# Layer 1's softmax denominators: from ScalarE's accumulator to products with a block of ones on TensorE

## The edit

In layer 1 alone, the exponentials are written without the accumulator. Behind the sixteen products of a row's weighted sums come sixteen more on the same turned exponentials, with blocks of a constant tile instead of the values; the constant has eight ones in each head's place, so that each head's sum lands on all 8 rows of that head, in the second 128 columns of the same bank. VectorE inverts these 128x128 values straight from PSUM ahead of the scaling. The small reciprocal, the spread, the product that turned it and its eviction are gone in layer 1. Turned exponentials are now evicted two groups by VectorE and two by ScalarE in each row. GpSimd fills the constant once.

```diff
@@ -240,6 +240,7 @@
         xh, xl = sb(mem, "xn_T_high", [D, 2, CT], F32R), sb(mem, "xn_T_low", [D, 2, CT], F32R)
     kop = sb(top, "k_operand", [128, RING, PAIRS, 2, CK], BF16)
     vx = sb(top, "v_spread", [S2, 2, 4 * 128])
+    ones_x = sb(top, "ones_spread", [S2, 4 * 32])
     lg = sb(top, "r_logits", [S, CB, E])
     mx8 = sb(top, "r_top", [S, CB, E])
     ix8 = sb(top, "r_index", [S, CB, E], U32)
@@ -264,9 +265,10 @@
 
             self.neg = buf("neg_rows", [S, 2, CB, S2], BF16) if l == 0 else neg1
             self.shift = buf("shift", [S, 2, H])
-            self.den = buf("den", [S, 2, H])
-            self.inv = buf("inverse", [S, 2, H])
-            self.invs = buf("inverse_spread", [S, 2, H, DH])
+            if l == 0:
+                self.den = buf("den", [S, 2, H])
+                self.inv = buf("inverse", [S, 2, H])
+                self.invs = buf("inverse_spread", [S, 2, H, DH])
             self.rden = buf("inverse_rows", [128, 2, S])
             self.expS = buf("exp", [S, RING_E, 4, S2])
             self.oT = buf("o_T", [128, RING_O, S])
@@ -326,7 +328,7 @@
 
 
     ld_first, ld_w, ld_rows = sem("ld_first"), sem("ld_w"), sems("ld_rows", 2)
-    const, kop_zero, spread0 = sem("const"), sem("kop_zero"), sem("spread0")
+    const, kop_zero, spread0, ones_done = sem("const"), sem("kop_zero"), sem("spread0"), sem("ones_spread")
     spare_in = sem("spare_rows")
     cols_done, tanh_done, bo_done, run0 = sem("cols"), sem("tanh"), sem("bo"), sem("r_run0")
     ln_stats, ln_aggr, ln_pow, ln_rstd = sems("ln_stats", 2), sems("ln_aggr", 2), sems("ln_pow", 2), sems("ln_rstd", 2)
@@ -377,10 +379,10 @@
         l, (u, r) = G // (4 * B), divmod(G % (4 * B), 4)
         if l == 0:
             on.wait_ge(taken_v, G + 1)
-        elif r < 3:
-            on.wait_ge(taken_v, 4 * B + 3 * u + r + 1)
+        elif r % 2 == 0:
+            on.wait_ge(taken_v, 4 * B + 2 * u + r // 2 + 1)
         else:
-            on.wait_ge(taken_a, u + 1)
+            on.wait_ge(taken_a, 2 * u + r // 2 + 1)
 
     def ln_slot(who, n):
         return 0 if who == 0 else 1 + n % 2
@@ -479,7 +481,7 @@
 
         def weighted_sums(l, i):
             U, k2 = l * B + i, i % 2
-            sums = ps[:, BANK_AV, 0:S]
+            sums, dens = ps[:, BANK_AV, 0:S], ps[:, BANK_AV, S:2 * S]
             for r in range(4):
                 wait_taken(on, 4 * U + r)
             on.wait_ge(v_spread, U + 1)
@@ -488,6 +490,11 @@
                 for j in range(4):
                     h, rows = 4 * j + g, slice(32 * j, 32 * j + 32)
                     ins = pe.matmul(sums[rows], vx[:, k2, h * 32:(h + 1) * 32], atts[l].expT[:, k2, h, :], start=(g == 0), stop=(g == 3), skip_group_check=True)
+            if l == 1:
+                on.wait_ge(ones_done, 2)
+                for g in range(4):
+                    for j in range(4):
+                        ins = pe.matmul(dens[32 * j:32 * j + 32], ones_x[:, g * 32:(g + 1) * 32], atts[l].expT[:, k2, 4 * j + g, :], start=(g == 0), stop=(g == 3), skip_group_check=True)
             ins.then_inc(av, 1)
 
         def turn_inverse(l, i):
@@ -553,7 +560,7 @@
                     scores(l, i, r)
                 if 0 <= s - LAG_TURN < 4 * B:
                     turn_exps(l, *divmod(s - LAG_TURN, 4))
-                if (s - LAG_ROWS) % 4 == 0 and 0 <= s - LAG_ROWS < 4 * B:
+                if l == 0 and (s - LAG_ROWS) % 4 == 0 and 0 <= s - LAG_ROWS < 4 * B:
                     turn_inverse(l, (s - LAG_ROWS) // 4)
                 if (s - LAG_SUM) % 4 == 0 and 0 <= s - LAG_SUM < 4 * B:
                     weighted_sums(l, (s - LAG_SUM) // 4)
@@ -707,11 +714,15 @@
             G = 4 * U + r
             on.wait_ge(row_max, G + 1)
             on.wait_ge(turned, G - RING_E + 1)
-            on.wait_ge(inverse, U - 1)
+            if l == 0:
+                on.wait_ge(inverse, U - 1)
             for u in range(4):
                 h = 4 * r + u
-                ins = act.activation(atts[l].expS[:, G % RING_E, u, :], ps[:, S_BANKS[G % 3], u * S2:(u + 1) * S2], ACT.Exp,
-                                     bias=atts[l].shift[:, i % 2, h:h + 1], accum_out=atts[l].den[:, i % 2, h:h + 1])
+                dst, src, bias = atts[l].expS[:, G % RING_E, u, :], ps[:, S_BANKS[G % 3], u * S2:(u + 1) * S2], atts[l].shift[:, i % 2, h:h + 1]
+                if l == 0:
+                    ins = act.activation(dst, src, ACT.Exp, bias=bias, accum_out=att0.den[:, i % 2, h:h + 1])
+                else:
+                    ins = act.activation(dst, src, ACT.Exp, bias=bias)
             ins.then_inc(exp_done, 1)
 
         def take_exps(l, i, r):
@@ -727,7 +738,7 @@
             act.copy(atts[l].rden[:, i % 2, :], ps[:, bank_of[("i", U)], 0:S]).then_inc(inv_rows, 1)
 
         def early(l, s):
-            if (s - LAG_ROWS) % 4 == 1 and 0 < s - LAG_ROWS < 4 * B:
+            if l == 0 and (s - LAG_ROWS) % 4 == 1 and 0 < s - LAG_ROWS < 4 * B:
                 take_inverse(l, (s - LAG_ROWS) // 4)
             for P in range(1, NCH + 2):
                 o, C, at = s - start_slot(l, P), l * NCH + P, prep_at(l, P)
@@ -769,7 +780,7 @@
             for s in range(SLOTS_MAIN):
                 i, r = divmod(s, 4)
                 early(l, s)
-                if l == 1 and r == (LAG_TURN + 3) % 4 and 0 <= s - LAG_TURN < 4 * B:
+                if l == 1 and (s - LAG_TURN) % 2 == 1 and 0 <= s - LAG_TURN < 4 * B:
                     take_exps(l, *divmod(s - LAG_TURN, 4))
                 if i < B:
                     exps(l, i, r)
@@ -901,6 +912,11 @@
             on.wait_ge(inverse, U + 1)
             on.wait_ge(inv_T, U - 1)
             dve.tensor_copy(atts[l].invs[:, i % 2], atts[l].inv[:, i % 2, :].rearrange("p (h o) -> p h o", o=1).broadcast_to([S, H, DH])).then_inc(inv_spread, 1)
+
+        def invert_sums(i):
+            on.wait_ge(av, B + i + 1)
+            on.wait_ge(o_T, B + i - 1)
+            dve.reciprocal(att1.rden[:, i % 2, :], ps[:, BANK_AV, S:2 * S]).then_inc(inv_rows, 1)
 
         def scale(l, i):
             U = l * B + i
@@ -1077,11 +1093,13 @@
                 early(l, s)
                 if i < B:
                     maxima(l, i, r)
-                if (s - LAG_INV) % 4 == 0 and 0 <= s - LAG_INV < 4 * B:
+                if l == 0 and (s - LAG_INV) % 4 == 0 and 0 <= s - LAG_INV < 4 * B:
                     invert(l, (s - LAG_INV) // 4)
-                if 0 <= s - LAG_TURN < 4 * B and (l == 0 or (s - LAG_TURN) % 4 < 3):
+                if l == 1 and (s - LAG_O) % 4 == 0 and 0 <= s - LAG_O < 4 * B:
+                    invert_sums((s - LAG_O) // 4)
+                if 0 <= s - LAG_TURN < 4 * B and (l == 0 or (s - LAG_TURN) % 2 == 0):
                     take_exps(l, *divmod(s - LAG_TURN, 4))
-                if (s - LAG_INV) % 4 == 0 and 0 <= s - LAG_INV < 4 * B:
+                if l == 0 and (s - LAG_INV) % 4 == 0 and 0 <= s - LAG_INV < 4 * B:
                     spread_inverse(l, (s - LAG_INV) // 4)
                 if (s - LAG_O) % 4 == 0 and 0 <= s - LAG_O < 4 * B:
                     scale(l, (s - LAG_O) // 4)
@@ -1406,6 +1424,10 @@
         clear_ring(0)
         clear_ring(1)
         pool.memset(vx[:], 0.0).then_inc(spread0, 1)
+        pool.memset(ones_x[:], 0.0).then_inc(ones_done, 1)
+        on.wait_ge(ones_done, 1)
+        ones_at = ones_x[:, :]
+        pool.memset(bass.AP(ones_at.tensor, ones_at.offset, [list(ones_at.ap[0]), [40, 4], [1, DH]]), 1.0).then_inc(ones_done, 1)
         left0(1, 0)
         part1(1, 0)
         powers(0, 0)
```

## The computation

```python
def _L1_xattn_ref(q, k, v, mask, w_q, b_q, w_k, b_k, w_v, b_v, w_o, b_o):
    ...
    scores = jnp.einsum('bhqd,bhkd->bhqk', qp, kp) / jnp.sqrt(jnp.float32(D_K))
    scores = jnp.where(mask, NEG, scores)
    attn = jax.nn.softmax(scores, axis=-1)
    out = jnp.einsum('bhqk,bhkd->bhqd', attn, vp)
    out = out.transpose(0, 2, 1, 3).reshape(q.shape[0], -1, D_MODEL)
    return out @ w_o.T + b_o
```

## The kernel as it stood

| | before |
|---|---|
| median of 3 runs | 993.99 us |
| lowest, highest | 986.24, 997.7 us |
| profiled execution, its time | 997.35 us |
| profiled execution, its span | 995.5 us |
| granted TensorE clock, mean | 0.918 |
| busy: TensorE, VectorE, ScalarE, GpSimd | 793.3, 660.9, 607.6, 601.5 us |
| mean of one, 560 to 780 us: eviction of turned exponentials, VectorE (L892), ScalarE (L721) | 681, 668 ns |
| the same: reciprocal of 128x16 (L897), spread of it (L903), eviction of the turned inverses (L727), turning it (L497, two matmuls, at 707.84 us) | 243, 484, 336, 390 ns |
| reciprocal of 128x4 (L984, at 707.35 us) | 180 ns |

### Profiler output for the unedited kernel

How to read it: one execution, slowest core, us unless ns; L and a number is a source line. 1 busy time by engine, 2 the same in 40 slices (tenths; PEclk the granted TensorE clock), 3 DMA queues, 4 the chain that set the end, 5 groups by cost and what they waited for, 6 DMA issues and landing times.

```text
span 995.5 us, 20448 instructions
## 1 busy us (share of the span) xinstructions
PE 793.3 (80%) x6552; PEld 629.7 (63%) x6552; DVE 660.9 (66%) x1882; ACT 607.6 (61%) x2578; POOL 601.5 (60%) x960
## 2 busy tenths in 40 slices
PE   2268989888973399998855767788887689999997
PEld 1145666666753399997544555566665478888885
DVE  1257899999963143454774778998897676666664
ACT  1367888888950254444755776799997453444442
POOL 6363777888687302031766788866432658777775
PEclk9679999999985599999778798999998999999998
DMA  6949697646336123224346267465400000000000
GB/s 166 235 102 276 160 258 208 154 125 134 88 75 223 47 77 84 78 78 108 74 108 139 55 176 163 130 146 141 91 12 22 1 22 22 22 22 22 11 12 21
DMA packets 81700, 101.68 MB, mean 102 GB/s; under 512 B 8209, under 2 KB 67670, under 8 KB 80665
## 3 DMA queue, kind: packets, MB, share of 16 engines
q1 hardware_dynamic: 77496, 92.13, 36.2%
q0 software_dynamic: 4096, 8.25, 3.1%
HBM read 63.32 MB, written 45.99 MB: 110 GB/s over the span
## 4 chain that ended last, share of the span: by engine, by line
PE 39%; DVE 17%; POOL 16%; issue 11%; ACT 11%; DMA 5%; SPq 0%; POOLq 0%; ACTq 0%; DVEq 0%
ACT exp L713 8%; PE psum L593 6%; PE psum L630 5%; PE psum L632 5%; PE psum L631 5%; DVE shift L880 4%; POOL scratch_xe L1311 2%; PE psum L490 2%; POOL xn_rows L1249 2%; PE psum L581 2%; POOL got_rows L1329 2%; PE psum L582 2%; PE psum L583 2%; POOL ln_rstd L1223 1%; DVE exp_T L892 1%
## 5 line engine op out<-in xcount | busy, mean ns | idle before, releaser
L713 ACT ACTIVATE exp<-psum,shift 128x120 f32<-128x120 f32 x1024 | 365.7, 431 | 116.0 <-DVE shift L880 115.6
L713 ACT ACTIVATION_READ_ACCUMULATOR exp<-psum,shift 128x1 f32 x1024 | 271.6, 276 | 0.0
L880 DVE TENSOR_REDUCE shift<-psum 128x4 f32<-128x480 f32 x256 | 165.7, 648 | 66.2 <-PE psum L468 65.0
L477 PE MATMUL psum<-ident,exp 128*120 128x128 f32 x1024 | 165.4, 286 | 40.9 <-DVE exp_T L892 26.2
L1399 POOL TENSOR_TENSOR q_operand<-q_operand 128x512 f32<-128x512 f32 x96 | 126.0, 1313 | 68.7 <-DVE q_operand L1178 64.3
L1178 DVE SCALAR_TENSOR_TENSOR q_operand<-psum,comb,q_operand 128x256 f32<-128x256 f32 x256 | 111.6, 479 | 78.7 <-ACT q_operand L830 78.7
L477 PEld LDWEIGHTS psum<-ident,exp 128*120 128x120 f32 x1024 | 121.4, 144 | 58.3 <-DVE exp_T L892 30.0
L830 ACT ACTIVATE q_operand<-psum 128x512 f32<-128x512 f32 x128 | 76.4, 599 | 121.1 <-PE psum L632 121.1
L1329 POOL DMA_INDIRECT got_rows<-scratch_y,slot_get x64 | 67.4, 1054 | 128.9 <-DMA scratch_y<-y_rows 111.1
L465 PE MATMUL psum<-neg_rows,const_bf 128*128 128x480 bf16 x256 | 100.0, 391 | 53.9 <-ACT exp L713 17.7
L630 PE MATMUL psum<-w_T_high,xn_T_high 128*128 128x512 f32 x256 | 108.2, 423 | 11.7 <-DVE w_T_low L1144 7.7
(11 more groups left out here) (143 smaller groups left out, 1618.6 us busy)
## 6 DMA issues: line engine op xcount, KB each, us to landing
q_operand<-scratch_q SPq DMA_DIRECT2D x32, 384.0 KB, 6.6
k_operand<-scratch_k SPq DMA_DIRECT2D x32, 360.0 KB, 6.1
scratch_q<-parts SPq DMA_DIRECT2D x16, 384.0 KB, 2.5
scratch_k<-parts SPq DMA_DIRECT2D x16, 360.0 KB
scratch_q<-parts SPq DMA_DIRECT2D x16, 256.0 KB, 2.1
scratch_xe<-in_zero_rows SPq DMA_DIRECT2D x8, 512.0 KB, 11.6
scratch_y<-in_zero_rows SPq DMA_DIRECT2D x8, 512.0 KB
scratch_k<-parts SPq DMA_DIRECT2D x16, 240.0 KB
```

The lines of the kernel that those rows point to most:

```text
L477: ins = pe.transpose(ps[0:S2, T_BANKS[G % 2], u * S:(u + 1) * S], atts[l].expS[:, G % RING_E, u, :], ident[:, :])
L713: ins = act.activation(atts[l].expS[:, G % RING_E, u, :], ps[:, S_BANKS[G % 3], u * S2:(u + 1) * S2], ACT.Exp, bias=atts[l].shift[:, i % 2 ...
L880: dve.tensor_reduce(atts[l].shift[:, i % 2, 4 * r:4 * r + 4], ps[:, S_BANKS[G % 3], 0:4 * S2].rearrange("p (h k) -> p h k", h=4), AX_X, AL ...
```

## On the chip

Change in run time: +0.81%.

| | before | after |
|---|---|---|
| median of 33 runs each | 995.51 us | 1001.78 us |
| lowest, highest | 985.28, 1001.39 us | 995.52, 1009.55 us |
| ratio to before, 95% interval | | 1.0081 (1.0061 to 1.0101) |
| profiled execution, its time | 997.35 us | 1006.74 us |
| span of the profiled execution | 995.5 us | 1004.9 us |

The ratios, here and in the table of the experiments, are of fast executions measured beside the kernel before, so they are not exactly the quotients of the medians, and the 982.37 us of the run without sum products is the median of eight executions of which two were slow (981.18 us for the six fast ones).

What follows compares the result with a forecast made beforehand. GpSimd and the clock bound before 600 us, VectorE to 680, ScalarE then TensorE to 760. Gains of 4 and 2 us less 2 at the end gave -4, 990 us, range 974 to 1010.

Steps and rivals of the forecast that it cites:

- The step that failed: 600 to 680 us: VectorE, busy 74.5 of 80, is fullest; about nine batch rows free 5 us, 4 counted as gain.
- The late stage: 680 to 760 us: eleven batch rows bring TensorE to about 76 us, it takes ScalarE's place; gain perhaps 2 us.
- The sizes: Layer 1's attention: large reciprocal 0.8 us and sum products 1.08 us a row; reads freed at least 0.4 a group.
- ScalarE's relief: Layer 1's attention: no accumulator reads or copy of turned inverses, one more eviction; ScalarE gains about 1.3 us a row.
- The rival: Layer 1's attention: TensorE stalls on VectorE's scaling, its extra 0.7 us a row lands in full: 1015 us; slower 0.28.
- Before 600 us: Attention before 600 us: GpSimd, busy 34 of 40 us, and a clock of 0.83 set the pace; little is won.
- The chain at the end of the attention: Last batch row of the attention: its chain grows by the sum products and large reciprocal, some 2 us.

## Review

### Why the prediction was wrong

The prediction was 990 us, a gain of 4; the kernel took 1001.78 us, a loss of 0.8% (1.0061 to 1.0101). The direction was wrong. The time lay inside the range of 974 to 1010 and within 1% of the kernel before, which had the highest chance (0.42), but that range held gains and losses alike and bears out no mechanism.

**The main cause.** The change trades about 22 us of relief for about 30 us that its new work, the sum products and the 128x128 reciprocal, adds to the kernel. With the sixteen sum products left out the kernel took 982.37 us (0.9867 of before), with a copy in place of the 128x128 reciprocal 987.87 us (0.9931), with neither 971.64 us (0.9775), against 1.0081 with both. So the products cost 21 us, the reciprocal 15 more than a copy, both together 30, each to about 4 us.

**The step that failed: new work was set against the stage's fullest engine.** The forecast reckoned that from 600 to 680 us VectorE (74.5 of 80 us busy) set the pace, that TensorE with 64 had room for the products, and that VectorE's 0.6 us a row would come out as a gain of 4 us. So the cost of the products in that stage was put at nothing. That stage lost: between batch rows 9 and 19, some 600 to 690 us, a row took 9.95 us in place of 9.19 (9.65 with the accumulators put back, 9.30 with the reciprocal moved behind an eviction, in one profile each). The busy shares did not give the pace there: VectorE, the fullest before, was busy 9 us less over the 80 us, and the rows came later. Scores, maxima, exponentials, turning and eviction go around TensorE, VectorE and ScalarE, each in a fixed order, with three banks for the scores. TensorE's block of weighted sums and sum products stands ahead of the next scores, so VectorE's wait for scores rose from 8.7 to 17.5 us in that stretch, while TensorE's wait for evictions, with the reciprocal on VectorE ahead of them, rose from 11.4 to 17.0. The wait for scores was 11.4 to 17.5 us in the four profiles that had the block there, and 8.3 to 10.3 in those where the sum products were left out or came later. With the same products issued one slot later on TensorE, behind the next group's scores, the kernel took 994.52 us (1.0003), 8 us less for the order alone. That shows that the place in the loop costs, and not only the amount of work. Through which wait the reciprocal's 15 us come is open: moving it by one instruction took waits away in one place and brought others. The clock has a part in all of this that no run separates: over these ten rows the mean granted clock was 0.91 before and 0.88 after, 0.96 with the products one slot later and 0.98 with neither cost.

**The late stage.** From 680 to 760 us a gain of 2 us was forecast, since ScalarE (76 of 80 us) would hand the pace to TensorE. From row 19 to row 29 a row took 7.29 us in place of 7.35, about 0.6 us over the ten rows, less than the profiles vary. The forecast was right that ScalarE would no longer set the pace (14 us less busy time) and that little would be won, but its reason was incomplete. With neither products nor large reciprocal a row took 6.41 us, so the relief was worth 0.9 us a row, and the new work took it back. It was not TensorE alone that did so: with the same products and a copy for the reciprocal a row took 6.73 us, and without the products but with the reciprocal 6.68.

**The sizes.** The reciprocal was put at 0.8 us from two small ones (16 elements in 0.24 us, 4 in 0.18) and took 0.95. The sum products took as long as the weighted sums, 1.06 to 1.08 us, as forecast, at the full clock; where the granted clock stood at 0.58 both blocks took 1.93. ScalarE's exponentials start 0.25 us apart without the read and 0.33 with it, so a group of four freed 0.3 us and not 0.4.

**What ScalarE's relief was worth.** With the accumulator output put back on the changed kernel's exponentials it took 1008.37 us (1.0123): 26 us of ScalarE's time from 600 to 760 us, and about 4 us of the kernel's, with intervals that overlap (1.0094 to 1.0153 against 1.0061 to 1.0101). That was measured with the products and the large reciprocal in place; without them the reads may be worth more. How the 22 us of relief divide among the reads, the small reciprocal, the spread, its turning and eviction, and the split of the evictions stays open.

**The rival.** The strongest way to a slower kernel was put at 1015 us: TensorE stalls on the scaling behind the large reciprocal, and its extra work lands in full. The time did go to the slower side and the reciprocal had a part in it, but TensorE's waits for `o_T` come to 0.5 us in layer 1's attention. The wait showed in the evictions instead. When the reciprocal was moved behind the eviction, the waits for the scaling came up to 9.0 us in the attention and those for VectorE's evictions fell from 32.4 to 18.7, and the kernel took 1002.46 us (1.0089), no better. The products did not land in full either: 21 of their 38 us of TensorE's time did.

**Before 600 us and at the end.** Little was forecast before 600 us and 0.7 us were lost by row 9. The chain at the end of the attention was put at +2 us; from the start of the last exponential to that of the last scaling it grew by 2.3, from 5.8 us (758.9 to 764.7) to 8.1 (766.1 to 774.2).

### What to carry to other kernels

When engines run in fixed orders with a few buffers between them, an addition to an engine with idle time isn't free: ask what the next instruction behind it feeds, and how long the consumer has work without it. The busy shares tell which engine is relieved; what the relief is worth takes a look at the waits on either side of the loop, and a run with the added work left out. Put a long block behind the instructions that others wait for: here that alone was worth 8 us with the same work.

### What the runs showed of the hardware

VectorE's reciprocal of 128x128 from PSUM took 947 ns and a copy of a block of that shape from PSUM 280. The reciprocal of 128x16, from SBUF, took 243, which gives an estimate of (947 - 243) / 112 = 6.3 ns for an element more. The Trainium skill, "VectorE: DVE Perf Modes", section "First, the fixed hardware budget", says that the reciprocal runs as an iterative divide with a repeat count of 8. No run here shows the divide by itself; the rows show that the reciprocal costs far more for an element than a copy.

An exponential with a bias column, 128x120, took 371 ns at the median and the next one started 0.25 us behind it; with the accumulator read between, 0.33 us:

```profile
start us, us, engine line op out<-in xcount [idle before <-releaser]
...
734.11 1.12 ACT L725 ACTIVATE exp<-psum,shift 128x120 f32<-128x120 f32 x4 [0.40 <-DVE shift L891]
...
737.72 0.27 DVE L926 TENSOR_TENSOR o_T<-psum,inverse_rows 128x128 f32<-128x128 f32 x1
...
738.43 1.08 PE L492 MATMUL psum<-exp_T,v_spread 120*32 120x128 f32 x32
```

Four exponentials in 1.12 us (734.11) are one of 0.37 and three more starts 0.25 apart; in the other two rows, of a late batch row, the scaling ends 0.4 us before the next weighted sums, as it did in the kernel before (710.60 and 711.04 us). The Trainium skill, "ScalarE: Activation LUTs", section "What ACT_TABLE_LOAD costs", gives 280 ns and 0.833 ns an element for an activation with such a bias, by which 120 elements take an estimated 380 ns; the trace agrees, with 371.

TensorE's blocks of sixteen products nearly doubled, 1.93 us in place of 1.08, where the mean granted clock was 0.58, right after 2 us in which TensorE had waited.
